# Softmax inverses of a cross-attention: twelve heads inverted inside the last head group and spread over the rows by DMA

### What does this kernel compute?

```python
residual = latents
h = jnp.concatenate([x, latents], axis=1)
q = (latents @ q_w + q_b).reshape(b, k_len, NH, DH)
kv = (h @ kv_w + kv_b).reshape(b, p + k_len, NH, DH, 2)
kmat, v = (kv[..., 0], kv[..., 1])
attn = jnp.einsum('bkhd,bnhd->bhkn', q, kmat) / DH
...
attn = jax.nn.softmax(attn.astype(jnp.float32), axis=-1).astype(q.dtype)
attn_out = jnp.einsum('bhkn,bnhd->bkhd', attn, v).reshape(b, k_len, H)
attn_out = attn_out @ out_w + out_b + residual
```

### What does the change do?

The 12 early sums are laid out as 48 rows of 128. VectorE inverts them with one reciprocal in step 9 of the last group. SyncE stores the inverses to a tensor in HBM (`inv_rows`) and reads them back with three broadcast transfers, one for each group of heads, [128 x 512] each: in the looped batches into the buffer of the exponentials once the last split is done, issued after the stacked rows and ahead of the last head's sums; in the last batch into a free part of the query rows. `scaled` takes them from there. B0 to B2 leave TensorE, and the last group's product has a bank and a semaphore of its own (`spread_last`). The order of the pieces at the end of a looped batch changes on VectorE, ScalarE and TensorE.

```diff
@@ -127,7 +127,7 @@
     for c in range(G):
         turn = [(i + 0.5, 1, turn_name(*of)) for i, of in max_turns(c, last).items()]
         out += [u for _, _, u in sorted(fillers(c, last) + turn)]
-    out += [f"B{k}" for k in range(KT)] if last else ["nV0", "nV1", "B0", "nV2", "B1", "nV3", "B2", "nV4", "B3"]
+    out += [] if last else [f"nV{t}" for t in range(TT + 1)]
     return out + [f"O{t}" for t in range(TT)]
 
 

@@ -303,8 +302,10 @@
         oa = oa_.rearrange("p (k n) -> p k n", k=KT)
         tok = tok_.rearrange("p (t n) -> p t n", t=TT)
         ctok = ct_[0:C, :]
-        s_early = ct_[C:C + EARLY, :]
-        s_last = ct_[3 * HD:3 * HD + HG * TT, 0:P]
+        s_early = ct_[C:C + EARLY * TT, 0:P]
+        s_last = ct_[3 * HD:3 * HD + HG * TT, P:2 * P]
+        inv_body = pf_[:, 0:(G - 1) * S].rearrange("p (k n) -> p k n", k=G - 1)
+        inv_rear = QS[:, 0, 0:G - 1, :].bitcast(F32)
         nm_main, nm_ctx, nm = nm_[:, 0:16], nm_[:, 16:32], nm_[:, 32:48]
 
         xT0_, cT0_, qg_, KB_, VB_, kk_, KM_, first_, PT_, aT_ = cut(RA, [

@@ -374,6 +375,10 @@
         o_free = sem("o_free")
         o_moved = [sem("o_moved0"), sem("o_moved1")]
         r_ready = sem("r_ready")
+        inv_stored = sem("inv_stored")
+        inv_spread = [sem(f"inv_spread{k}") for k in range(G - 1)]
+        o_scaled = sem("o_scaled")
+        b_full = sem("b_full")
         as_hi = sem("as_hi")
         as_lo = sem("as_lo")
         xres_loaded = sem("xres_loaded")

@@ -469,6 +474,10 @@
 
             return (4 * B if L.index else 0) + steps(L) * (q // 2 + 1) - 1 + q % 2
 
+        def spread_bank(last):
+
+            return bank[use1("O1", last) % 2 if last else 2]
+
         passed = sem("passed")
 
         def wait_apart(eng, *waits):

@@ -597,11 +606,26 @@
                     def sums(h):
                         sp.wait_ge(sg_ready, at(0, b, H, h + 1))
                         row = sg[2 * HD:2 * HD + 1, h % 2, :]
-                        if h < EARLY:
-                            sp.dma_start(s_early[h:h + 1, :], row).then_inc(o_moved[h % 2], 16)
+                        rows_of, first = (s_early, 0) if h < EARLY else (s_last, EARLY)
+                        sp.dma_start(rows_of[(h - first) * TT:(h - first + 1) * TT, :],
+                                     row.rearrange("o (t n) -> o t n", t=TT)).then_inc(o_moved[h % 2], 16)
+
+                    def inverses_out():
+
+                        wait_apart(sp, (r_ready, at(0, b, 2, 1)))
+                        sp.dma_start(inv_rows.rearrange("h (t n) -> (h t) n", t=TT), s_early).then_inc(inv_stored, 16)
+
+                    def inverses_in(inv):
+
+                        wait_apart(sp, (inv_stored, at(0, b, 16, 16)))
+                        if last:
+                            wait_apart(sp, (s_full, at(0, b, BSTEP, 3 * NSTEP)))
                         else:
-                            sp.dma_start(s_last[(h - EARLY) * TT:(h - EARLY + 1) * TT, :],
-                                         row.rearrange("o (t n) -> o t n", t=TT)).then_inc(o_moved[h % 2], 16)
+                            wait_apart(sp, (p_lo, at(0, b, BSTEP - LO_POOL, BSTEP - LO_POOL)),
+                                       (p_lo_pool, at(0, b, LO_POOL, LO_POOL)))
+                        for k in range(G - 1):
+                            sp.dma_start(inv[:, k, :], inv_rows[k * HG:(k + 1) * HG, :].unsqueeze(1)
+                                         .to_broadcast([HG, HD, S])).then_inc(inv_spread[k], 16)
 
                     wait_apart(sp, (stored1, at(0, b, 16 * TT, 0)))
                     if last:

@@ -640,6 +664,10 @@
                             wait_apart(sp, (pb_free, at(0, b, USES, use1(f"{pre}Q{nc_}", last) + 1)))
                             parts(0, nb, nc_)
                         sums(HG * c)
+                        if c == G - 1:
+                            inverses_out()
+                            if last:
+                                inverses_in(inv_rear)
                         if (SHIFT + TURN) // 2 in turned:
                             turned_row((SHIFT + TURN) // 2)
                         if ahead:

@@ -655,6 +683,8 @@
                         sums(HG * c + 2)
                         if ahead:
                             pair(1)
+                    if not last:
+                        inverses_in(inv_body)
                     sums(H - 1)
                     if last:
 

@@ -1224,7 +1254,7 @@
                     def as_hi_(k):
                         if k == 0:
                             wait_apart(act, (pv_step, at(0, b, BSTEP, BSTEP)))
-                        wait_apart(act, (pb_free, at(0, b, USES, use1(f"B{k}", last) + 1)))
+                        wait_apart(act, (o_scaled, at(0, b, G, k + 1)))
                         act.activation(AS[0][:, :, k, :], oa[:, k, :].rearrange("p (t n) -> p t n", t=TT),
                                        ACT.Identity, bias=par("v_b1", k)).then_inc(as_hi, 1)
 

@@ -1232,13 +1262,13 @@
                         hi(b, "nV0")
                         hi(b, "nV1")
                         o_out(H - 1)
+                        hi(b, "nV2")
                         as_hi_(0)
-                        hi(b, "nV2")
+                        hi(b, "nV3")
                         as_hi_(1)
-                        hi(b, "nV3")
                         as_hi_(2)
+                        as_hi_(3)
                         hi(b, "nV4")
-                        as_hi_(3)
                     else:
                         o_out(H - 1)
                         for k in range(KT - 1):

@@ -1643,13 +1671,11 @@
                         dve.tensor_tensor(oa[HD * j:HD * j + HD, h // HG, :], bank[6 + h % 2][HD:2 * HD, :],
                                           sg[0:HD, h % 2, :], ALU.add).then_inc(o_free, 1)
 
-                    def inverse(q):
-
-                        if q == 0:
-                            for r in range(2):
-                                dve.wait_ge(o_moved[r], at(0, b, 128, 16 * EARLY // 2))
-                        part = s_early[:, q * P:(q + 1) * P]
-                        dve.reciprocal(part, part).then_inc(r_ready, 1)
+                    def inverse():
+
+                        for r in range(2):
+                            dve.wait_ge(o_moved[r], at(0, b, 128, 16 * EARLY // 2))
+                        dve.reciprocal(s_early, s_early).then_inc(r_ready, 1)
 
                     def inverse_last():
                         for r in range(2):

@@ -1657,11 +1683,15 @@
                         dve.reciprocal(s_last, s_last).then_inc(r_ready, 1)
 
                     def scaled(k):
-                        n = use1(f"B{k}", last)
-                        if k == KT - 1:
-                            dve.wait_ge(o_free, at(0, b, H, H))
-                        dve.wait_ge(pb_full, at(0, b, USES, n + 1))
-                        dve.tensor_tensor(oa[:, k, :], bank[n % 2][:, :], oa[:, k, :], ALU.mult).then_inc(pb_free, 1)
+
+                        if k < KT - 1:
+                            inv = inv_rear if last else inv_body
+                            dve.wait_ge(inv_spread[k], at(0, b, 16, 16))
+                            dve.tensor_tensor(oa[:, k, :], oa[:, k, :], inv[:, k, :], ALU.mult).then_inc(o_scaled, 1)
+                            return
+                        dve.wait_ge(o_free, at(0, b, H, H))
+                        dve.wait_ge(b_full, at(0, b, 1, 1))
+                        dve.tensor_tensor(oa[:, k, :], spread_bank(last)[:, :], oa[:, k, :], ALU.mult).then_inc(o_scaled, 1)
 
                     def as_lo_(k):
                         dve.wait_ge(as_hi, at(0, b, KT, k + 1))

@@ -1686,6 +1716,8 @@
                             h, t = divmod(n - LAG - 2, TT + 1)
                             if t == TT and h >= 0:
                                 o_sum(h)
+                            if c == G - 1 and i == 9:
+                                inverse()
                             if last and c == G - 1:
                                 if i == OPEN_NORM:
                                     norm_stats(LAYERS[1], 0)

@@ -1703,23 +1733,21 @@
                     lo_p(BSTEP - 1)
                     o_sum(H - 2)
                     if not last:
-                        inverse(0)
-                        inverse(1)
                         lo(b, "nV0")
-                        inverse(2)
-                        inverse(3)
+                        scaled(0)
                         lo(b, "nV1")
+                        scaled(1)
                         o_sum(H - 1)
-                        for k in range(2):
-                            scaled(k)
-                            as_lo_(k)
-                            lo(b, f"nV{k + 2}")
+                        scaled(2)
+                        lo(b, "nV2")
                         inverse_last()
-                        scaled(2)
+                        as_lo_(0)
+                        lo(b, "nV3")
+                        as_lo_(1)
```

(46 more changed lines are left out.)

### Where does the old version spend its time?

One profiled execution on the slowest core, in us unless ns is written; L12 is line 12 of the kernel. 1 busy time (PEld: TensorE's weight loads), 2 busy tenths in 40 slices (PEclk: granted clock), 3 DMA queues, 4 the chain that ended last, 5 costly groups with the idle time before them and its releaser, 6 DMA issues.

```text
span 1733.7 us, 23381 instructions
## 1 busy us (share of the span) xinstructions
PE 1586.6 (92%) x7033; PEld 1210.1 (70%) x7033; DVE 986.3 (57%) x1629; ACT 691.5 (40%) x1275; POOL 547.2 (32%) x543
## 2 busy tenths in 40 slices
PE   4788787889999999799999999999987999999998
PEld 4667676667787878676666667666743777887886
DVE  4665656465333343378867886786887564333332
ACT  3433333333111111268837866883876341111110
POOL 3231235510404060434614443461575402212000
PEclk9888989999999999899999999999986999999999
DMA  5001114500101032533322322332331600000011
GB/s 186 5 31 37 60 31 140 205 26 3 46 0 49 0 99 86 193 102 96 115 83 86 124 74 98 90 119 78 101 91 37 212 12 31 18 20 28 0 49 48
DMA packets 60411, 126.19 MB, mean 73 GB/s; under 512 B 9989, under 2 KB 10378, under 8 KB 60322
## 3 DMA queue, kind: packets, MB, share of 16 engines
q1 hardware_dynamic: 53282, 102.13, 18.1%
q0 software_dynamic: 7040, 23.07, 4.4%
HBM read 90.25 MB, written 34.60 MB: 72 GB/s over the span
## 4 chain that ended last, share of the span: by engine, by line
PE 73%; DVE 12%; issue 6%; ACT 5%; DMA 2%; POOL 1%; SPq 0%; DVEq 0%; ACTq 0%; POOLq 0%
PE bank L2227 19%; PE bank L2239 19%; PE bank L2075 6%; DVE RA L1378 4%; PE bank L2111 3%; PE bank L2125 3%; PE bank L2088 3%; PE bank L2134 3%; PE bank L2126 3%; PE bank L2071 2%; PE bank L1873 2%; PE bank L1897 2%; PE bank L1948 1%; DMA RA<-rows_ 1%; PE bank L1937 1%
## 5 line engine op out<-in xcount | busy, mean ns | idle before, releaser
L2239 PE MATMUL bank<-W,RA 128*128 128x512 f32 x1536 | 379.7, 399 | 6.4 <-DVE RA L1378 6.2
L2227 PE MATMUL bank<-RA,W 128*128 (+1 forms) x1536 | 374.8, 396 | 2.9 <-issue 2.3
L2239 PEld LDWEIGHTS bank<-W,RA 128*128 128x128 f32 x1536 | 287.0, 189 | 79.0 <-DVE RA L1378 11.6
L2227 PEld LDWEIGHTS bank<-RA,W 128*128 128x128 f32 x1536 | 287.1, 188 | 75.1 <-issue 6.1
L928 POOL TENSOR_TENSOR RA<-FA,RA 128x512 fp32r<-128x512 f32 (+1 forms) x160 | 224.0, 1405 | 316.5 <-ACT FA L1197 316.0
L1270 ACT ACTIVATE FA<-bank,cols 128x512 f32<-128x512 f32 x128 | 88.1, 688 | 541.7 <-PE bank L2227 541.7
L1775 DVE CAST RA<-FA 128x512 fp32r<-128x512 f32 x128 | 63.1, 493 | 358.3 <-ACT FA L1270 358.3
L1378 DVE TENSOR_TENSOR RA<-FA,RA 128x512 fp32r<-128x512 f32 (+1 forms) x292 | 241.0, 826 | 8.1 <-ACT RA L1017 2.1
L1196 ACT ACTIVATE RA<-bank 128x512 fp32r<-128x512 f32 (+1 forms) x320 | 191.3, 598 | 109.3 <-PE bank L2111 103.8
L1617 DVE TENSOR_REDUCE FA<-bank 128x1 f32<-128x512 f32 x256 | 172.8, 687 | 65.9 <-PE bank L2088 58.0
L1197 ACT ACTIVATE FA<-bank 128x512 f32<-128x512 f32 (+1 forms) x320 | 190.6, 596 | 0.0
(11 more groups left out here) (158 smaller groups left out, 1830.8 us busy)
## 6 DMA issues: line engine op xcount, KB each, us to landing
RA<-k_parts SPq DMA_DIRECT2D x96, 144.0 KB
FA<-after_layer SPq DMA_DIRECT2D x12, 1024.0 KB, 5.9
RA<-q_parts SPq DMA_DIRECT2D x96, 128.0 KB
k_parts<-FA SPq DMA_DIRECT2D x16, 576.0 KB, 3.0
after_att<-FA SPq DMA_DIRECT2D x32, 256.0 KB, 2.0
q_parts<-FA SPq DMA_DIRECT2D x16, 512.0 KB, 2.6
raw<-in_L_xattn_mlp_w_dram POOLq DMA_DIRECT2D x32, 256.0 KB, 3.5
RA<-after_att SPq DMA_DIRECT2D x10, 512.0 KB, 7.5
```

What stands on the lines that cost most here:

```text
L2227: op = pe.matmul(bank[FC1_BANK[i]][:, :], W[:, slot, a, k, i * P:(i + 1) * P], yT_[:, ds(b * (2 * KT * S) + (d * KT + k) * S, S)], start=( ...
L2239: op = pe.matmul(bank[4 + t][:, :], gs[:, a, i, t * P:(t + 1) * P], W[:, slot + 1, d, i, :], start=(i == 0 and a == 0 and d == 0), stop=(i ...
```

### How long did it take before?

| | before |
|---|---|
| median of 3 runs | 1729.02 us (1727.19 to 1734.57) |
| profiled execution, its own time | 1735.5 us |
| its span | 1733.7 us |
| mean granted clock of TensorE | 0.958 |
| busy: PE / DVE / ACT / POOL | 92% / 57% / 40% / 32% of the span |
| DMA | 126.19 MB, mean 73 GB/s |
| chain that ended last | PE 73%, DVE 12%, issue 6%, ACT 5%, DMA 2% |

### What did the forecast say?

TensorE's order of work at each batch's end in the second attention was taken as the bound. Three looped batches gain 7.5 us, the last 4.0 us, together 11.5: 1729.0 to 1717.5 us, range 1709 to 1727 us.

### What happened to the run time?

The edit cost 0.57% of the run time.

| | before | after |
|---|---|---|
| median of 17 runs each | 1727.49 us (1722.26 to 1734.57) | 1735.9 us (1731.74 to 1743.93) |
| ratio of after to before | | 1.0057, 95% interval 1.0043 to 1.007 |
| profiled execution: its own time, its span | 1735.5, 1733.7 us | 1735.56, 1733.7 us |
| busy: PE / DVE / ACT / POOL | 92% / 57% / 40% / 32% | 91% / 56% / 40% / 32% |
| DMA | 126.19 MB | 129.43 MB |

The change made the kernel slower by 0.57%, some 10 us. The two profiled executions happen to have the same span: the one of the kernel before was 8 us above its median, the one after lay at its median. So the loss isn't read from the spans but from the stretches where the kernels differ.

A forecast was written before the change was run, and what follows sets the result against it.

The forecast's parts named there:

- the time of the three broadcasts: At the end of each looped batch, three 256 KB broadcasts should land near 1029, 1030 and 1031 us.
- The row in hand: The profile row of a 512 KB transfer that landed after 2.6 us, cited for the broadcasts' time.
- the first of the two paths: At a batch's end the first product delays release of V1's bank; V3 waits some 0.5 us.
- What the removal is worth: Three of four spreads leave TensorE: 3.3 us per looped batch, 6.2 us in the last.
- The reciprocal in step 9: On VectorE beside the row maxima, one reciprocal over 48 partitions, estimated 0.95 us, costs each looped batch 0.6 us.
- The last batch: Gains 6.2 us, less 2.2 for the reciprocal beside the norm and broadcasts landing after step 17: 4.0 us.
- The slower case: Broadcasts queue behind stacked rows and land 4 us late; every batch loses about 2.5 us, near 1739 us; chance 0.06.

### Why was the prediction wrong?

The forecast was 1717.5 us, a gain of 11.5 us; the change cost about 10 us (ratio 1.0057, 1.0043 to 1.007). The step that failed is the time of the three broadcasts that bring the inverses back from HBM, 256 KB each, at the end of each looped batch.

- **Main cause: the broadcasts took 2.67 us each, not about 1.** The forecast had them land 1 us apart, from a 512 KB store that landed after 2.6 us. In the changed kernel the three products on VectorE that wait for them start 2.68 and 2.65 us apart, while the trace has 98 GB/s at a DMA busy share of 0.26. The first was issued 1.0 us ahead of the end of P·V, about where the forecast's rows put it, but the products started 4.2, 6.9 and 9.6 us behind that end, where 2.1, 3.1 and 4.1 were forecast. The 512 KB store has 128 rows outermost; the broadcast reads 4 rows outermost, each repeated 32 times. In another run each row was first copied four times in HBM, so that 16 rows stood outermost, and the rest stayed as changed. The same bytes then moved at 256 to 287 GB/s with a share near 1, and the kernel went from 1.0057 to 0.9937 of the kernel before: 1.2% or some 20 us, the whole loss and the forecast gain with it. The ends of the three batches account for 19.4 us of that in the traces. The Trainium skill, "DMA: Bandwidth & Descriptors", section "Why a DMA increments its semaphore by 16 and not by 1", says that a copy runs on the largest number of engines up to 16 that divides the outermost sizes of both sides (sizes of 1 left out); for 4 and 128 that is 4 of 16, for 16 and 128 all 16. By that rule, the shares of 0.26 and of 0.96 to 1.04 in the traces agree. The row in hand gave a total latency for another shape; a rate for this shape was not to be read from it.
- **How late broadcasts reach TensorE.** The first product stands on VectorE ahead of the instruction that frees the bank of value projection V1, which V3 needs, and the inverse of the last head group stands behind the third product. So in the end of the second looped batch TensorE stood 2.80 us and 3.46 us, where before its four waits there made 1.86 us together (0.31, 0.47, 0.47, 0.61). The forecast saw the first of the two paths and priced it at 0.5 us, "about what it waits now"; the second it did not have.
- **A cost that was not in the sum: the clock.** Behind the second wait TensorE was granted 0.54 of its clock for six microseconds, nearly all at the 1.2 GHz level; the last group's spread took 2.04 us for 1.15 and projection V4 4.51 us for 3.01, together 2.4 us. The parts nearly close: 26.5 us before, less 3.3 for three spreads, less 1.9 and plus 6.3 for waits, plus 2.4 for the clock, gives 30.0 us; measured were 29.65 us in this batch. In the first one, 30.23 us, the split is another: waits of 2.69 and 2.00 us, and V3, too, at the lower clock (4.54 us).
- **What the removal is worth was right.** Three spreads of 1.09 to 1.12 us were priced at 3.3 us a batch and the batch's end at 3.1 us net. With the 16-row broadcasts it fell from 26.5 to 23.5 us, 3.0 us.
- **The reciprocal in step 9 was priced at 0.6 us a batch and showed less.** It takes 0.95 us, as estimated. The main part of a batch, from first score to last P·V, took 124.90 and 123.42 us after the change and 125.96 and 124.62 us before, but at different granted clocks: 0.99 and 1.00 after, 0.97 and 0.99 before. At like clocks the two kernels are alike: at 0.99, 124.62 us before, 124.20 with the change in the last batch alone, 124.90 after and 124.39 with 16-row broadcasts; at 0.97, 125.96 and 125.39 without the reciprocal in step 9, 125.61 and 125.59 with it (VectorE's order changed). The means differ by less than 0.3 us, and single stretches scatter by more.
- **The last batch came out near its forecast.** 4.0 us of gain was forecast; with the change there alone the kernel measured 3.8 us less (ratio 0.9978, 0.9961 to 0.9995), an interval of 0.9 to 6.7 us. In the two profiled executions TensorE's busy time from the previous output to the last fell from 144.45 to 138.32 us, 6.1 us for the 6.2 us of three spreads, and its idle time there rose from 15.65 to 18.28 us, 2.6 us for the 2.2 us that were set against it. Those are one execution each, and the same changed last batch took 156.6, 154.6 and 150.4 us in three executions at granted clocks of 0.87, 0.89 and 0.91, so the size is no closer known than the interval.
- **The slower case was seen, with too small a chance.** The sentence on how it might come out slower named late broadcasts that hold V1's release, at 1739 us, and gave slower 6%. It blamed a queue of stacked rows ahead, and that wasn't it: the last packet of those rows ended at 1023.97 us, the first packet of the broadcasts started at 1024.45 us, 1.4 us after its issue, as against 1.3 us for a transfer with nothing ahead of it in the kernel before, and the broadcasts then took 8.7 us. That its 1739 us lies near the measured 1735.9 us is partly luck: it had about 2.5 us lost in every batch, reciprocals included, where three batches lost 3.4 us each and the last one gained.
- **What stays open.** The batch ends lose 10.3 us and the last batch gains 3.8 us, together 6.5 us of loss; the ratio says 9.8 us (7.4 to 12.1). The difference of some 3 us is within the two intervals taken together and was not traced to a stretch.

The late release is not the only harm. In a further run the broadcasts stayed slow, but the low parts that free V1's and V2's banks, and the last group's inverse, moved ahead of products on VectorE. The kernel still took 1.0027 of the time before (1.0013 to 1.0041): a 2 KB transfer of the last head's sums, issued behind the broadcasts, took 8.54 us, and TensorE waited 4.95 us for what hangs on it. So both paths have one root, the slow transfers.

### What carries over to other kernels?

Price a new transfer by a row of the same shape, or by its outermost sizes, not by one of the same bytes; a small share of busy DMA engines beside a wait for a DMA tells that the layout and not the amount is slow. Here 16 rows to read from in place of 4 took the same bytes from 98 to over 250 GB/s, at the price of a 96 KB copy made beforehand. Work taken off a bound engine is paid back where its replacement stands ahead of the instruction that frees that engine's next buffer. A wait can cost again behind it: after waits of 2.80 and 3.46 us TensorE worked on at the lower clock, while with waits of 1.44 and 0.79 us the clock stayed full.

### What did the runs show of the hardware?

- The same 256 KB broadcast moved at 98 GB/s when it read 4 rows and at 256 to 287 GB/s when it read 16. A packet of 2048 bytes took 84 ns in the first case and a median of 104 ns in the second; the difference is that 4 were under way at a time, or some 14.
- A transfer of 2 KB issued behind three of the slow ones took 8.54 us; its four packets started only with the last of theirs and took 27 ns each. The Trainium skill, "DMA: Bandwidth & Descriptors", section "Why a DMA increments its semaphore by 16 and not by 1", also says that a copy on fewer than 16 engines, issued from SyncE, takes the lowest-numbered ones; these 2 KB go out as four rows, so by that rule they would share the four engines of the broadcasts. The trace is in agreement, but no run separates the engines.
- A reciprocal cost nearly the same for 12, 16 and 48 partitions of 128 elements: 0.89 to 0.94, 0.95 and 0.95 us, against 0.69 us for a product over 128 x 512.
